# Placing the expert rows of three chunks during the attention, and the fourth chunk's rows in the blocks left open

**Trace summary.** The page is one execution under the profiler, slowest core; times in us unless marked ns, Lnnn a source line. Parts: engine busy times, 40 slices in busy tenths (PEclk is TensorE's granted clock), DMA queues, the critical chain, the costliest instruction groups (busy, mean ns, idle before and its releaser), DMA issues.

```text
span 630.7 us, 12292 instructions
## 1 busy us (share of the span) xinstructions
PE 520.0 (82%) x4025; PEld 298.1 (47%) x4025; DVE 436.0 (69%) x1024; ACT 330.3 (52%) x571; POOL 262.1 (42%) x286
## 2 busy tenths in 40 slices
PE   2999967799999899976774788998698686949990
PEld 2533334477776454534321323324222476949980
DVE  6898937889999745576791796999181256736671
ACT  0878976579997001110332453663776375626660
POOL 3000004034445303232273797994136242677541
PEclk9999985899999799988677899998899898979995
DMA  8999953000100420114965121003014553778843
GB/s 308 417 420 422 382 172 126 18 19 18 34 17 1 98 49 0 39 37 127 134 80 126 37 72 43 1 1 79 1 53 155 142 150 108 187 217 238 283 135 112
DMA packets 57734, 79.77 MB, mean 126 GB/s; under 512 B 13632, under 2 KB 51056, under 8 KB 53328
## 3 DMA queue, kind: packets, MB, share of 16 engines
q1 hardware_dynamic: 53728, 73.71, 40.2%
q0 software_dynamic: 2496, 5.15, 2.3%
q10 hardware_dynamic: 1456, 0.22, 0.2%
HBM read 64.63 MB, written 12.05 MB: 122 GB/s over the span
## 4 chain that ended last, share of the span: by engine, by line
PE 43%; DVE 15%; issue 9%; ACT 5%; POOL 4%; SPq 3%; DMA 3%; DVEq 0%; POOLq 0%; ACTq 0%
PE ps L1437 8%; PE ps L1713 6%; PE ps L1365 6%; PE ps L1348 5%; DVE A L2174 5%; PE ps L1735 4%; PE ps L1612 3%; POOL slots_in L935 3%; PE ps L1514 2%; PE ps L1604 2%; SPq L667 2%; ACT A L1170 1%; PE ps L1462 1%; PE ps L1697 1%; DVE A L2271 1%
## 5 line engine op out<-in xcount | busy, mean ns | idle before, releaser
L2174 DVE TENSOR_REDUCE A<-ps 128x1 f32<-128x512 f32 (+3 forms) x160 | 85.9, 602 | 10.3 <-PE ps L1514 9.2
L1170 ACT ACTIVATE A<-ps 128x1024 f32<-128x1024 f32 (+3 forms) x80 | 67.3, 891 | 40.8 <-PE ps L1604 40.5
L897 POOL TENSOR_TENSOR G<-G,A 128x1024 f32<-128x1024 f32 (+3 forms) x40 | 73.9, 1880 | 23.5 <-ACT A L1170 23.4
L1437 PE MATMUL ps<-A,G 128*128 128x512 f32 x128 | 62.1, 618 | 0.0
L1271 PE MATMUL ps<-R,G 128*128 128x512 f32 x128 | 59.2, 605 | 0.9 <-DVE G L1814 0.8
L1713 PE MATMUL ps<-A 128*128 128x128 f16 (+1 forms) x828 | 59.1, 231 | 0.6 <-issue 0.6
L1514 PE MATMUL ps<-A 96*128 96x512 f16 (+3 forms) x160 | 50.0, 371 | 7.3 <-DVE A L2174 4.6
L1713 PEld LDWEIGHTS ps<-A 128*128 128x128 f16 (+1 forms) x828 | 54.2, 108 | 1.2 <-issue 0.8
L1365 PE MATMUL ps<-R 128*128 128x128 f16 x768 | 48.9, 221 | 6.2 <-DVE x L1934 4.1
L1365 PEld LDWEIGHTS ps<-R 128*128 128x128 f16 x768 | 45.9, 99 | 14.2 <-issue 5.3
L1034 ACT ACTIVATE R<-ps,b 128x512 f32<-128x512 f32 x64 | 43.9, 686 | 16.4 <-PE ps L1348 14.2
(11 more groups left out here) (267 smaller groups left out, 960.1 us busy)
## 6 DMA issues: line engine op xcount, KB each, us to landing
A<-in_adj_t SPq DMA_DIRECT2D x16, 1024.0 KB, 17.0
A<-w_split SPq DMA_DIRECT2D x46, 341.0 KB, 4.4
R<-in_adj_in SPq DMA_DIRECT2D x7, 1024.0 KB, 7.9
xn<-in_adj_in SPq DMA_DIRECT2D x5, 1024.0 KB, 12.8
xT<-in_adj_in SPq DMA_DIRECT2D x4, 1024.0 KB, 12.6
slots_in<-R SPq DMA_DIRECT2D x1, 2944.0 KB, 22.6
A<-in_f_w SPq DMA_DIRECT2D x16, 170.5 KB
w_split<-A SPq DMA_DIRECT2D x8, 341.0 KB, 5.2
```

The costliest lines, as they stand in the source:

```text
L897: pool.tensor_tensor(total, total, probabilities(n, pair)[:, :, t0:CW], ALU.add).then_inc(s_sum, 1)
L1170: act.activation(probabilities(n, pair)[:, :, t0:CW], ps[:, 2 * pair:2 * pair + 2, t0:CW], ACT.Exp, scale=1.0 / (SQ * SQ * float(HD) ** 0. ...
L1437: last = pe.matmul(ps[:, c % 2, :], G[:, j, :], A[:, j, CW * c:CW * c + CW], start=(j == 0 and c > 0), stop=(j == NT - 1), skip_group_chec ...
L2174: dve.reduce_max(pm[:, h, t % TPC, b:b + 1], ps[:, bank, 0:width], AX_X).then_inc(s_rmf, 1)
```

**Starting point.**

| | before |
|---|---|
| median of 3 runs | 629.62 us |
| the profiled execution: its own time, and its span | 632.43 us, 630.7 us |
| TensorE matmul busy | 520.0 us, 82% |
| VectorE busy | 436.0 us, 69% |
| ScalarE busy | 330.3 us, 52% |
| GpSimd busy | 262.1 us, 42% |
| slots computed | 46 |

**Reference program.**

```python
def _L1_ffn_ref(x, ln1_w, ln2_w, wq, wk, wv, wo, router_w, w1, w2, w3):
    h = _rmsnorm(x, ln1_w)
    ...                               # q, k, v with rope, 4 heads of 32, 2 of keys and values
    att = softmax(where(causal, q @ k.T / sqrt(32), -1e30))
    x = x + (att @ v) @ wo.T
    flat = _rmsnorm(x, ln2_w).reshape(-1, 128)
    probs = softmax(flat @ router_w.T, axis=-1)          # 8 experts
    tp, ti = top_k(probs, 2)
    tp = tp / (sum(tp, axis=-1, keepdims=True) + 1e-09)
    weights = sum(tp[..., None] * one_hot(ti, 8), axis=1)
    for e in range(8):
        hh = silu(flat @ w1[e].T) * (flat @ w3[e].T)     # 341 hidden units
        out = out + weights[:, e:e+1] * (hh @ w2[e].T)
    return x + out
```

**Patch.** The groups become 12 tiles (chunks 0 to 2) and 4 tiles (chunk 3). The rows of chunks 0 to 2 go first into full blocks of their expert; what remains of each expert goes to one open block for that expert. Chunk 3's rows fill the open blocks and then take fresh ones. This needs 39 slots for any routing. The first 17 slots hold full blocks in every routing, so their rows are read as soon as the first group is scattered; the others are read after the second. The chain of each of chunks 0, 1 and 2 is moved by a chunk, into the steps of chunk 1, 2 and 3, a unit or two at a step. Its division is now done as that of chunk 3 was (transpose the sums, take 16 reciprocals per row, spread them back by matmul), and its squares are summed on ScalarE. Chunk 3's chain begins and ends one or more slots earlier. The router takes its top two from the logits, not from the probabilities. The pairs of outputs of chunks 0 to 2 are read and added at the end. Of the placement functions the diff shows the new text alone.

```diff
-GT = NT // GROUPS
-GS = (2 * GT * P + E1 * (P - 1)) // P
-SLOTS = GROUPS * GS
+GTS = (NT - TPC, TPC)
+FIRST = (2 * GTS[0] * P - E1 * (P - 1) + P - 1) // P
+SLOTS = (2 * T + E1 * (P - 1)) // P
+IDS = ((0, FIRST), (FIRST, SLOTS))
+OPEN_END = 2 * GTS[0] + E1
...
-        BATCHES = [(0, 2, G_flat), (2, 15, G_flat[:, 2 * RW:]), (15, 22, A[:, 4, 2 * CW:]), (22, 23, R[:, ROWS_AT:]),
-                   (23, 25, A[:, 5, 2 * CW:]), (25, 30, A[:, 5, 2 * CW + 2 * RW:]), (30, 38, R[:, ROWS_AT + RW:]),
-                   (38, 46, R[:, ROWS_AT + 9 * RW:])]
+        BATCHES = [(0, 2, G_flat), (2, 9, G_flat[:, 2 * RW:]), (9, 15, G_flat[:, 9 * RW:]), (15, 17, A[:, 4, 2 * CW:]),
+                   (17, 19, A[:, 4, 2 * CW + 2 * RW:]), (19, 22, A[:, 4, 2 * CW + 4 * RW:]), (22, 29, A[:, 5, 2 * CW:]),
+                   (29, 39, R[:, ROWS_AT:])]
         NB = len(BATCHES) // 2
-        assert BATCHES[-1][1] == SLOTS and ROWS_AT + 17 * RW <= 4 * T
+        assert BATCHES[NB - 1][1] == FIRST and BATCHES[-1][1] == SLOTS and ROWS_AT + 10 * RW <= 4 * T
...
-        behind = {(2, NC * 3 - 1): [("div", 0)], (0, 0): [("elu", 3), ("t", 2)], (0, 1): [("stat", 3)], (0, 2): [("rows1", 3)], (0, 3): [("t", 3)]}
-        follow = {0: [("div", 1), ("out", 0)], 1: [("out", 1)], 2: [("rows", 0), ("rows", 1)], 3: [("tr", 0), ("tr", 1)],
-                  4: [("logit", 0), ("logit", 1), ("choose", 0), ("rows2", 0)], 5: [("choose", 1), ("rows2", 1)],
-                  6: [("choose", 2)], 7: [("rank", 0)], 9: [("div", 2)], 11: [("out", 2)], 12: [("rows", 2)], 13: [("tr", 2), ("rows2", 2)], 14: [("logit", 2)]}
+        behind = {(0, 0): [("elu", 3), ("t", 2)], (0, 1): [("stat", 3)], (0, 2): [("rows1", 3)], (0, 3): [("t", 3)]}
+        chain_units = {(1, 1): [("dt", 0)], (1, 2): [("db", 0)], (1, 3): [("out", 0)], (1, 4): [("sq", 0), ("ms", 0)],
+                       (1, 6): [("rows", 0)], (1, 7): [("tr", 0), ("rows2", 0)],
+                       (2, 0): [("logit", 0)], (2, 1): [("dt", 1)], (2, 2): [("db", 1)], (2, 3): [("out", 1)],
+                       (2, 4): [("sq", 1), ("ms", 1)], (2, 6): [("rows", 1)], (2, 7): [("tr", 1)], (2, 8): [("rows2", 1), ("logit", 1)],
+                       (3, 0): [("dt", 2)], (3, 1): [("db", 2)], (3, 2): [("out", 2), ("sq", 2), ("ms", 2)], (3, 3): [("rows", 2)],
+                       (3, 4): [("tr", 2)], (3, 5): [("logit", 2), ("choose", 0), ("rows2", 2)], (3, 6): [("exp", 0)],
+                       (3, 7): [("rank", 0)]}
...
-        PAIRS_AT = 38
-        OUT_FIRST = 10
+        OUT_FIRST = 8
         LOW_AT = {(0, 1): 0, (0, 2): 1, (1, 0): 2, (1, 2): 3, (1, 5): 4}
-        STEPS_AT = {7: (0, 2), 8: (2, 8), 9: (8, 14), 10: (14, CHOSEN), 11: (CHOSEN, CHOSEN + 6), 12: (CHOSEN + 6, PLACED)}
+        STEPS_AT = {6: (0, 7), 7: (7, CHOSEN), 8: (CHOSEN, WEIGHED), 9: (WEIGHED, 31), 10: (31, POSITIONED[1]),
+                    11: (POSITIONED[1], ROUTE_STEPS[1])}
...
                 if b % NB == 0:
-                    sp.wait_ge(s_in[b // NB], 16 * 2 * GT)
+                    sp.wait_ge(s_in[b // NB], 16 * 2 * GTS[b // NB])
...
-                sp.wait_ge(s_scat[g], 16 * GS)
-                for c in range(2 * g, 2 * g + 2):
+                sp.wait_ge(s_scat[g], 16 * (OPEN_END, SLOTS - OPEN_END)[g])
+                for c in (range(NC - 1), range(NC - 1, NC))[g]:
...
-                if n == GS + WB - 2:
+                if n == FIRST + 3:
                     for b in range(NB, 2 * NB):
                         load_batch(b)
-                if n == PAIRS_AT:
-                    load_pairs(0)
-            store(0)
-            store(1)
+            load_pairs(0)
+            for c in range(NC - 1):
+                store(c)
             load_pairs(1)
-            store(2)
-            store(3)
+            store(NC - 1)
...
-            router_root(0)
-            router_root(1)
+            router_root(2)
+            for c in range(NC - 1):
+                residual(c)
             low_weights(7)
-            residual(0)
-            residual(1)
             pool.wait_ge(s_empty, AGAIN + 32)
-            pool.wait_ge(s_fn2, 2)
-            pool.wait_ge(s_route, ROUTE_STEPS)
-            for t in range(GT):
+            pool.wait_ge(s_fn2, NC - 1)
+            pool.wait_ge(s_route, POSITIONED[0])
+            for t in range(GTS[0]):
                 for which in range(2):
                     scatter_rows(0, t, which)
-                if t == 2:
-                    router_root(2)
-            residual(2)
-            router_root(3)
-            residual(3)
+            router_root(NC - 1)
+            residual(NC - 1)
+            pool.wait_ge(s_fn, NC)
+            chain(pool.tensor_copy(second_rows[:, TILES[1], 0:D], first_rows[:, TILES[1], 0:D]))
             for n in range(OUT_FIRST):
                 scatter_output(n)
-            pool.wait_ge(s_fn2, NC)
-            pool.wait_ge(s_route, 2 * ROUTE_STEPS)
-            for t in range(GT):
+            pool.wait_ge(s_route, ROUTE_BASE[1] + POSITIONED[1])
+            for t in range(GTS[1]):
                 for which in range(2):
                     scatter_rows(1, t, which)
             for n in range(OUT_FIRST, SLOTS):
...
+            slot_high(0)
             for k in range(SLOTS):
                 if k + 1 < SLOTS:
                     slot_high(k + 1)
+                if k == 2:
+                    row_squares(NC - 1)
                 if k == 3:
-                    row_squares()
+                    router_rows(NC - 1, 0)
                 if k == 5:
-                    router_rows(NC - 1, 0)
-                if k == 6:
                     high_of_rows(NC - 1)
-                    router_rows(NC - 1, 1)
-                if k == 8:
+                if k == 7:
...
                 elif what[0] == "dt":
-                    pe.wait_ge(s_od, NC)
+                    c = what[1]
+                    pe.wait_ge(s_od, c + 1)
                     for q in range(TPC):
-                        last = pe.transpose(ps[:, bank, P * q:P * q + P], d_sb[NC - 1][:, P * q:P * q + P], ident[:, :])
+                        last = pe.transpose(ps[:, bank, P * q:P * q + P], d_sb[c][:, P * q:P * q + P], ident[:, :])
                 elif what[0] == "db":
+                    pe.wait_ge(s_rmf, unit_no[("dt", what[1])] + 1)
                     for q in range(TPC):
                         last = pe.matmul(ps[:, bank, P * q:P * q + P], inverse_rows[:, P * q:P * q + P],
                                          ident[:, :], start=True, stop=True)
                 elif what[0] == "out":
                     c = what[1]
-                    if c < NC - 1:
-                        pe.wait_ge(s_yT, c + 1)
+                    pe.wait_ge(s_rmf, unit_no[("db", c)] + 1)
...
             for k in range(SLOTS + 2):
                 if k + 1 < SLOTS:
                     slot_transpose(k + 1)
-                if k == 7:
-                    pe.wait_ge(s_rmf, unit_no[("tr", NC - 1)] + 1)
-                    unit(("logit", NC - 1))
-                if k == 11:
-                    unit(("rank", 1))
+                if k == 0:
+                    unit(("dt", NC - 1))
                 if k < SLOTS:
                     hidden1(k)
                 if k == 0:
-                    unit(("dt", NC - 1))
+                    unit(("db", NC - 1))
                 if k == 1:
-                    unit(("db", NC - 1))
-                if k == 2:
                     unit(("out", NC - 1))
+                if k == 4:
+                    unit(("tr", NC - 1))
                 if k == 5:
-                    unit(("tr", NC - 1))
+                    unit(("logit", NC - 1))
+                if k == 8:
+                    unit(("rank", 1))
                 if k >= 2:
                     output1(k - 2)
...
+            by = lambda v: v.rearrange("p (a b) -> p a b", b=E1)
+            over_tiles = lambda v, g: v.unsqueeze(1).broadcast_to([P, GTS[g], E1])
+            def upto_each(g, count):
+                return dve.tensor_tensor(by(cmp_sb[g][:, 0:E1 * E1]), count.unsqueeze(1).broadcast_to([P, E1, E1]), upto[:, :, :],
+                                         ALU.mult)
+            def rows_of_experts(step, g, w):
+                if step == 0:
+                    return dve.tensor_tensor(hot_pos[g].rearrange("p (n t e) -> p n t e", n=2, e=E1), lg1[:, 3:5, w, :],
+                                             by(pos[g]).unsqueeze(1).broadcast_to([P, 2, GTS[g], E1]), ALU.mult)
+                if step == 1:
+                    return dve.reduce_sum(pos_f[g], by(hot_pos[g]), AX_X)
+                return dve.tensor_copy(pos_i[g], pos_f[g])
+            def experts_of_slots(g, ends_at):
+                n, m = IDS[g][1] - IDS[g][0], ends_at.shape[1]
+                return dve.tensor_tensor(expert_cmp[:, 0:n * m].rearrange("p (s e) -> p s e", e=m),
+                                         ends_at.unsqueeze(1).broadcast_to([1, n, m]),
```

(192 more changed lines are left out.)

167 lines of the change are left out of this document (69 added, 98 removed).

**Forecast.** The prediction took rows reaching their slots and TensorE working through the slots to bound the last 135 us. Its terms, 498 + 50 + 47 + 16 = 611 us of span, gave a median of 609 us, range 598 to 619 us.

**Effect.** Run time went up by 0.91%.

The changed kernel takes 638.01 us (median of 12 runs, 633.98 to 640.35), the kernel before 631.75 us (12 runs): a ratio of 1.0091, 95% interval 1.0063 to 1.012. It is slower by 0.9%; 609 us was forecast.

The account below looks back on a forecast made before the run.

Parts of the forecast that it names:

- the start as unchanged, near 498 us: First slot's start: unchanged near 498 us (497 before), set by scattering even if the attention ends sooner.
- the time from there until the second group's rows are in use: From the first slot's start: second group's rows in about 50 us after it, against 67 before; 8 scatters remain.
- the slots behind that: Expert slots after the second group's rows arrive: 22 slots at 2.1 us each give 47 us.
- the tail: End of the span after the last slot's matmuls: about 16 us, about 18 before, with one chunk's pairs last.
- cost of the moved chains: Chunks 1 and 2, where VectorE (19 of 20 us) and GpSimd (20 of 20) have no room: 4 to 8 us lost.
- The longer scatter: First group's row scatters before the first slot: 24 for 16, about 31 us at one per 1.28 us.
- the removed divisions at the start of chunk 3: Start of chunk 3: the long divisions go, with reciprocals of 3.4 us each on VectorE.
- the first 17 slots: TensorE after the first slot's start: does 17 slots in about 38 us, then some 12 us of idle time.
- a gap in the chain that ended last: Kernel before, between the slot groups: TensorE idle from 548.4 to 564.7 us while the second group's rows are scattered.
- the first 23 slots: Kernel before, TensorE ahead of the second group's rows: 51 us for 23 slots.
- the way to the other side: Chunks 1 and 2: chains stall VectorE 10 us each, long scatter delays first slot to 520 us; 632 us; slower 0.04.

**Why the prediction was wrong.**

The cause of the measured 0.9%: the first slot starts 24.7 us later (522.6 us for 497.9), and fewer slots with a shorter wait for the second group give back only 17.8 us. Of the 24.7 us, 18.2 were lost by the end of chunk 2's attention (16.3 of them in chunks 1 and 2, which took the moved chains), 7.1 in the longer scatter, and the stretch between gave 0.6 back.

**The step that failed: "the start as unchanged, near 498 us".** The forecast added four terms: the first slot's start, the time from there until the second group's rows are in use, the slots behind that, and the tail, 498 + 50 + 47 + 16 = 611 us. In the profile they are 522.6, 53.0, 45.2 and 16.8 us: 637.6 us. Three terms are right within about 3 us; the first is off by 24.6. Three errors went into it.

- *The cost of the moved chains was estimated at 4 to 8 us, from the idea that VectorE and GpSimd were full.* Chunks 1 and 2 grew by 16.3 us over the kernel before, and with the chains of chunks 0 and 1 put back behind chunk 2 they took 92.4 us for 112.1: the chains cost 19.7 us there (112.1 was 113.9 in a second profile of the same attention). Nor was a full engine what set it: in chunk 2, from 410 to 430 us, VectorE was busy 14.9 of 20 us after the change and GpSimd 16.2, where before they had been busy 19.0 and 20.0. A chain is a string of short instructions that goes round all four engines, and here an engine that reached its link before the link in front was done stood still, with all its later work. In chunk 2 ScalarE stood for 10.5 us in three such places, ahead of exponentials that TensorE's next step needs. The Trainium skill says the same of the queues in "PSUM — Partial Sum Buffer", section "Engine vs sequencer instructions": those of ScalarE, VectorE and GpSimd are strictly first in, first out; the trace agrees, since no exponential passes the three waits. TensorE waited for those exponentials in its turn, 1.8 us in one place, and in the 4 us behind that wait its granted clock was 0.57 of full speed.
- *The longer scatter was counted, about 31 us for 24, but set off against a gain that did not come.* The scatters do run at one per 1.28 us and took 29.9 us for 22.8. Without the last eight of them (chunk 2's rows then take no part in the expert layer) the first slot came 9.1 us sooner and the kernel took 626.8 us, 0.9961 of the kernel before.
- *The gain meant to pay for it, the removed divisions at the start of chunk 3, was nothing.* From the end of chunk 2 to the first scatter it is 39.8 us, before 40.4. Before, that stretch held the division of chunk 1 and the end of chunk 0's. Now chunk 2 is in the first group, and its whole chain (division, projection, norm, transpose, logits, choice, places) has to run in that stretch before a single row, even of chunk 0, can be scattered. A group is placed no sooner than its last chunk's chain allows.

**What was right, and what was luck.** The 22 slots behind the second group's rows took 45.2 us, 2.1 each, and the tail 16.8 us, near the forecast 47 and 16. The second group's rows were used 53.0 us after the first slot (forecast 50, before 67), but the two parts of that forecast were both off: the first 17 slots took 47.2 us, not 38, and TensorE then stood for 5.3 us, not 12. The errors nearly cancel. They come from one misreading. The forecast took a gap in the chain that ended last, 548.4 to 564.7 us, for 16 us in which TensorE was idle; there that chain ran through GpSimd's scatters, while TensorE worked on slots until 556.2 us and stood for 8.0 us. So the first 23 slots took 58.3 us, 2.5 each, and not 51. The forecast also named the way to the other side, a first slot near 520 us and 632 us in all, and gave slower only 4%. The price of the chains was an estimate that no run stood behind, and eight more scatters lay in series in front of the first slot; 4% was too low for that.

**How much of the stretch is waits.** With the same instructions, but ScalarE asking for each result one or more steps later, the kernel took 628.9 us, 0.9987 of the kernel before (0.9966 to 1.0008), and the first slot came 7.8 us earlier: the whole loss of 0.9% is undone by the order alone. With this and only 16 scatters it took 618.8 us, 0.9757. Chunks 1 and 2 took 106.0 us with the later asks, so some 13.6 us of the chains' cost stay there. Added work is a part of that. In chunk 2, which repeated within 0.01 us at a granted clock of 1.00, the doubling of TensorE's part of the chains added 2.7 us to its busy time and 2.0 us to the chunk, and the doubling of VectorE's part added 1.4 us and 0.9 us. With the later asks the chains' units add 4.2 us of busy time to TensorE in that chunk and 5.2 us to VectorE, and the chunk is 5.8 us longer than without them (50.4 for 44.6). In chunk 1, which varied by 2.5 us, the runs can't tell work from waits, and neither doubling shows in the kernel's time (0.9988 and 0.9971 of the kernel before). What GpSimd's 3.4 us more in chunk 2 cost, and what the lower clock in chunk 1 cost (0.85 for 0.89), was not tested.

**What would not have helped.** Moving the chains of chunks 0 and 1 back behind chunk 2, with the rest of the change kept, made chunk 2 end at 427.1 us, as before, and the kernel slower, 643.5 us: three chains then stand one behind another, some 9 us apart, and the first scatter came 64.9 us after chunk 2's end.

**What to carry to other kernels.**

Work moved under another stage is priced first by the waits it puts into in-order engines, and the room that busy shares show says nothing of those: ask, for each link, on which engine it lands and what is due next there, and let every engine reach its link a step after the link in front is surely done. Once the waits are gone, the work itself counts on engines that are nearly full. Before a batch is made larger so that less is padded, find what releases it: all of it waits for its slowest member's chain, and its serial part (here the scatters, 1.28 us each) lies in front of the first use. When a forecast says "unchanged" for a start time, write out the terms that are to cancel and check each in the trace. And a gap of one engine in the chain that ended last is no idle time: read that from the engine's own timeline.

**What the runs showed of the hardware that was not expected.**

Where engines are so closely coupled, the noise is not spread evenly. With the results asked for later, chunk 2 took 50.39 and 50.40 us in two kernels with the same attention, at a granted clock of 1.00 throughout; chunk 1 took 55.6 and 53.1 us, at 0.85 and 0.84. So a few us in one profile prove little in chunk 1, and 1 us can be read in chunk 2. There 28 matmuls made twice, 2.7 us more of TensorE's busy time, lengthened the chunk by 2.0 us, although TensorE had been idle for 5.1 of its 50.4 us: in a ring of waits that idle time was little room for work. And a wait can cost twice: in the changed kernel, after 3 us in which TensorE was busy for 0.9, its granted clock was 0.57 for 4 us, and a group of 8 matmuls (128x512, f32) that took 1.06 us before took 1.85 us.
